# Scores in one block, and the counting and placing of a group one step later, in a vision-transformer layer

### What does this kernel compute?

```python
h = concat([cls, patches @ W.T + b]) + pos_embedding     # 32 x 37 x 256
n = layernorm(h)
q, k, v = heads(n @ Wq + bq), heads(n @ Wk + bk), heads(n @ Wv + bv)   # 16 heads of 16
att = softmax(causal(q @ k.T / 4))
y = (att @ v) @ Wo + bo
h = h + layernorm(y) * gamma + beta
n2 = layernorm(h)
prob = softmax(n2 @ switch_w + switch_b)                 # 8 experts
e = argmax(prob)                                         # one expert for each token
h = h + max(prob) * (gelu(n2 @ w1[e] + b1[e]) @ w2[e] + b2[e])
```

### What does the change do?

The scores of a group are one function without halves: four masks, then the products of the four strips in turn, and the first two banks are reported after the sixth of eight products. On ScalarE all sixteen exponentials stand together and the route exponential behind them. Counting (TensorE), ranks and slots (VectorE), the scatter (GpSimd) and the row write (SyncE) of group t-4 move from step t to step t+1. Embedding a row group waits until the rows six groups earlier have been copied away.

```diff
--- before.py
+++ after.py
@@ -382,8 +382,8 @@
                 if t == 3:
                     sp.wait_ge(b1_copied, 1)
                     sp.dma_start(b1_dram.rearrange("e (f n) -> (e f) n", n=P), b1_turned).then_inc(b1_written, 16)
-                if runs(t, 4):
-                    write_rows(t - 4, place)
+                if runs(t, 5):
+                    write_rows(t - 5, 1 - place)
 
             for t in range(GROUPS - 2):
                 step(t, t % 2)
@@ -392,7 +392,8 @@
             for t in range(GROUPS - 2, LAST):
                 if runs(t + 1, 0):
                     load_patches(t + 1)
-                write_rows(t - 4, t % 2)
+                write_rows(t - 5, (t - 5) % 2)
+            write_rows(G, G % 2)
 
             def load_w1(q):
 
@@ -455,11 +456,12 @@
                     fill_payload(t - 4, place)
                 if runs(t, 1):
                     add_beta(t - 1)
-                if runs(t, 4):
-                    scatter_ids(t - 4, place)
+                if runs(t, 5):
+                    scatter_ids(t - 5, 1 - place)
 
             def finish():
 
+                scatter_ids(G - 3, 1)
                 fill_payload(G - 2, 0)
                 fill_payload(G - 1, 1)
                 scatter_ids(G - 2, 0)
@@ -636,11 +638,9 @@
                 if runs(t, 4):
                     copy_normed2T(t - 4)
                 if runs(t, 1):
-                    softmax(t - 1, (0, 1))
+                    softmax(t - 1, range(4))
                 if runs(t, 4):
                     route_numer(t - 4)
-                if runs(t, 1):
-                    softmax(t - 1, (2, 3))
 
             def finish():
 
@@ -774,21 +774,20 @@
                              start=(k == 0), stop=(k == KE - 1))
                 ins.then_inc(v_made, 1)
 
-            def score(g, half):
-
-
-                if half == 0:
-                    pe.wait_ge(k_copied, g + 1)
-                for r in (2 * half, 2 * half + 1):
+            def score(g):
+
+                pe.wait_ge(k_copied, g + 1)
+                for r in range(4):
                     if later(g):
                         pe.wait_ge(probsT_made, 4 * g - 3 + r)
                     mm(scores[r][0:T, 0:4 * T], ident_b, causal, start=True, stop=False, skip_group_check=True)
                 for c in range(KE):
                     two = slice(2 * c * T, 2 * (c + 1) * T)
-                    for r in (2 * half, 2 * half + 1):
+                    for r in range(4):
                         ins = mm(scores[r][0:T, two], qT[32 * r:32 * r + 32, c * T:(c + 1) * T],
                                  kT[32 * r:32 * r + 32, two], start=False, stop=True, skip_group_check=True)
-                ins.then_inc(scored, 1)
+                        if c == 1 and r % 2 == 1:
+                            ins.then_inc(scored, 1)
 
             def turn_probs(g):
                 for r in range(4):
@@ -859,6 +858,8 @@
             def step(t, place):
                 if runs(t, 0) and not (isinstance(t, int) and t == 1):
                     embed(t)
+                if runs(t, 5):
+                    count(t - 5)
                 if isinstance(t, int) and t == 0:
                     embed(1)
                     pe.wait_ge(embed_loaded, 16 * EMBED_LOADS)
@@ -891,7 +892,7 @@
                 if runs(t, 4):
                     turn_normed2(t - 4, place, t - 4)
                 if runs(t, 1):
-                    score(t - 1, 0)
+                    score(t - 1)
                 if early:
                     turn_normed(t)
                     turn(p_b1, b1_sb[:, :], ident[:, :]).then_inc(b1_turn, 1)
@@ -899,14 +900,11 @@
                     route(t - 4)
                 if runs(t, 2):
                     project_out(t - 2)
-                if runs(t, 1):
-                    score(t - 1, 1)
-                if runs(t, 4):
-                    count(t - 4)
 
             def finish():
 
 
+                count(G - 3)
                 turn_probs(G)
                 weigh(G, (G + 1) % 2)
                 turn_inverse(G)
@@ -1038,6 +1036,8 @@
             def embed_rows(g):
 
                 dve.wait_ge(embedded, g + 1)
+                if later(g, IN_FLIGHT):
+                    dve.wait_ge(payload_copied, 2 * (g - IN_FLIGHT) + 2)
                 v.tensor_tensor(hidden_of(g), p_h, position_sb[0:T, :], ALU.add) \
                     .then_inc(hidden_made, 1)
 
@@ -1205,6 +1205,8 @@
             def step(t, place):
                 if runs(t, 0):
                     embed_rows(t)
+                if runs(t, 5):
+                    place_rows(t - 5, 1 - place)
                 if runs(t, 2):
                     invert(t - 2)
                 if runs(t, 0):
@@ -1234,19 +1236,13 @@
                     d_row_moments(t - 3)
                 if runs(t, 1):
                     find_top(t - 1, 0)
+                    find_top(t - 1, 1)
+                if runs(t, 2):
+                    attention_rows(t - 2)
                 if runs(t, 4):
                     pick(t - 4)
                 if runs(t, 2):
-                    attention_rows(t - 2)
-                if runs(t, 1):
-                    find_top(t - 1, 1)
-                if runs(t, 4):
-                    rank_rows(t - 4, place)
-                if runs(t, 2):
                     row_stats(1, attn[0:T, :], attn_made, t - 2, c_stats)
-                if runs(t, 4):
-                    keep_own_rank(t - 4)
-                    set_slots(t - 4, place)
                 if runs(t, 2):
                     row_moments(1, t - 2, c_stats, c_moments)
                 if t == 1:
@@ -1280,6 +1276,7 @@
             dve.wait_ge(dve_ready, 3)
             def finish():
 
+                place_rows(G - 3, 1)
                 invert(G)
                 widen_inverse(G)
                 inverse_deviations(GROUPS + 1)
```

### Where does the old version spend its time?

The page is one execution under the profiler, slowest core; times in us unless marked ns, Lnnn a source line. Parts: engine busy times, 40 slices in busy tenths (PEclk is TensorE's granted clock), DMA queues, the critical chain, the costliest instruction groups (busy, mean ns, idle before and its releaser), DMA issues.

```text
span 333.5 us, 7655 instructions
## 1 busy us (share of the span) xinstructions
PE 273.8 (82%) x2505; PEld 181.4 (54%) x2505; DVE 205.9 (62%) x688; ACT 176.6 (53%) x597; POOL 88.2 (26%) x114
## 2 busy tenths in 40 slices
PE   8579999999999999997863150879999989999960
PEld 7357788787787786875542150235444434444430
DVE  1555676887888878877578704236655755468540
ACT  1028778788687697784711202446444654357420
POOL 0010001032130330321202114553555445453211
PEclk9799999999999999996555585699999999999996
DMA  7683773761450644100000115686676566766200
GB/s 232 207 317 127 300 296 114 308 195 39 160 179 26 190 161 164 30 17 14 16 18 23 29 30 157 222 259 216 198 238 196 161 183 230 222 194 213 70 18 16
DMA packets 17715, 49.88 MB, mean 150 GB/s; under 512 B 2987, under 2 KB 3529, under 8 KB 15629
## 3 DMA queue, kind: packets, MB, share of 16 engines
q1 hardware_dynamic: 13452, 37.82, 33.7%
q0 software_dynamic: 4224, 11.58, 11.4%
HBM read 45.38 MB, written 4.03 MB: 148 GB/s over the span
## 4 chain that ended last, share of the span: by engine, by line
PE 53%; ACT 13%; DMA 12%; DVE 8%; issue 6%; SPq 3%; another core or an unknown queue 2%; POOL 0%; ACTq 0%; DVEq 0%; POOLq 0%
PE bank L962 11%; PE bank L981 10%; ACT arena L590 10%; PE bank L789 5%; DMA ids_dram<-token_now,slot 4%; PE bank L762 4%; DMA b_sb<-in_b_dram 3%; PE bank L741 3%; PE bank L798 3%; PE bank L773 3%; PE bank L993 2%; PE bank L822 2%; PE bank L830 2%; PE bank L785 2%
## 5 line engine op out<-in xcount | busy, mean ns | idle before, releaser
L590 ACT ACTIVATE arena<-bank,top 111x111 f32<-111x111 f32 x176 | 59.4, 385 | 18.8 <-DVE top L1102 18.8
L981 PE MATMUL bank<-arena 128*32 128x256 f32 x528 | 49.8, 382 | 3.3 <-issue 2.6
L962 PE MATMUL bank<-expert_weights,arena 128*32 x88 | 41.9, 619 | 4.1 <-issue 1.6
L981 PE MATMUL bank<-expert_weights,arena 128*32 x176 | 43.9, 381 | 0.8
L962 PE MATMUL bank<-arena 128*32 128x512 f32 x264 | 42.1, 619 | 0.0
L590 ACT ACTIVATION_READ_ACCUMULATOR arena<-bank,top 111x1 f32 x176 | 42.0, 239 | 0.0
L675 ACT ACTIVATE arena<-expert_weights 128x1024 f32 x22 | 23.2, 1061 | 33.2 <-remote 29.2
L668 ACT ACTIVATE arena<-expert_weights 128x1024 f32 x22 | 23.2, 1057 | 28.1 <-DMA rows_dram<-arena 13.6
L1390 DVE COPY arena<-expert_weights 128x1024 f32 x22 | 15.5, 702 | 32.9 <-remote 24.2
L451 POOL DMA_INDIRECT ids_dram<-token_now,slot x11 | 15.3, 1387 | 74.0 <-DVE slot L1189 40.5
L1102 DVE TENSOR_REDUCE top<-bank 111x4 f32<-111x444 f32 x44 | 25.2, 614 | 11.5 <-PE bank L789 11.5
(11 more groups left out here) (129 smaller groups left out, 539.6 us busy)
## 6 DMA issues: line engine op xcount, KB each, us to landing
expert_weights<-in_experts_dram SPq DMA_DIRECT2D x16, 1024.0 KB, 7.8
arena<-in_experts_dram SPq DMA_DIRECT2D x22, 512.0 KB
arena<-in_patches_dram SPq DMA_DIRECT2D x10, 333.0 KB, 5.6
rows_dram<-arena SPq DMA_DIRECT2D x11, 222.9 KB
arena<-in_w_embed_dram SPq DMA_DIRECT2D x3, 256.0 KB, 3.6
arena<-in_w_qk_dram SPq DMA_DIRECT2D x1, 512.0 KB
arena<-in_rows_dram SPq DMA_DIRECT2D x1, 512.0 KB, 4.8
arena<-in_masks_dram SPq DMA_DIRECT2D x1, 344.3 KB
```

The source lines that it names most:

```text
L590: ins = nc.scalar.activation(probs[0:T, n * T:(n + 1) * T], scores[r][0:T, j * T:(j + 1) * T], ACT.Exp, bias=top[0:T, n:n + 1], accum_out= ...
L962: ins = mm(p_hidden[half][rows_of(strip), :], xT[:, k * P + strip * STRIP:k * P + (strip + 1) * STRIP], w1, start=(k == 0), stop=(k == KE ...
L981: ins = mm(p_ffn[q % 2][rows_of(strip), 0:EMBED], hT[:, f * P + strip * STRIP:f * P + (strip + 1) * STRIP], w2, start=(f == 0), stop=(f == ...
```

### How long did it take before?

| what | before |
|---|---|
| median of 3 runs | 333.33 us (330.83 to 334.44) |
| the profiled execution, its time | 335.3 us |
| the profiled execution, its span | 333.5 us |
| mean granted TensorE clock | 0.903 |
| busy: PE, VectorE, ScalarE, GpSimd | 273.8, 205.9, 176.6, 88.2 us |

### What happened to the run time?

The edit cost 2.1% of the run time.

| | before | after |
|---|---|---|
| median | 334.39 us (10 runs) | 341.19 us (10 runs) |
| ratio after to before, 95% interval | | 1.0206 (1.0159 to 1.0253) |
| span of the profiled execution | 333.5 us | 339.9 us |
| PE busy, VectorE busy, ScalarE busy | 273.8, 205.9, 176.6 us | 263.0, 200.7, 176.6 us |

The kernel is slower by 2.1%, or 6.8 us by the medians.

A forecast was written before the change was run, and what follows sets the result against it. The prediction took a loop through ScalarE and VectorE as the bound: seven steps at +1.2 us, about +8 us, less a 2.0 us wait in the last step, net +6 us. It gave 339.5 us, range 334.5 to 344 us.

The forecast's parts named there:

- the loop through ScalarE and VectorE: Steps from the sixth on: exponentials, reciprocal, normalised rows, masks, scores and maxima bound each step, about 13.3 us.
- four masks instead of two: Scores: the first maxima wait 0.54 us for the pair, some 0.37 us more at the pace of their starts.
- TensorE's order: Alternative bound: if it sets the step, ten steps at 0.9 us saved give about 325 us; faster by over 1%: 0.12.
- the late ranks: VectorE: the reciprocal comes after the route exponential, 0.28 us, and ranks and slots, 0.8 us: about 1.1 us more.
- four strips run in the time of two: TensorE's scores: four strips in the 1.01 us that two take would win up to 0.9 us a step.
- these terms make +1.2 us a step: Each routing step: late ranks +1.1, exponentials without the route exponential -0.3, later maxima +0.4 us.
- only seven steps pay: Seven steps carry the late ranks, each +1.2 us, so about +8 us.
- 2.0 us wait for the second half of the scores: Last step of attention: the exponentials stood 2.0 us waiting for these scores, and that wait goes.
- row writes and scatters have slack: Row writes and scatters, made one step later, have most of a step of slack.
- The sum: Whole kernel: seven steps give about +8 us, the last step's 2.0 us wait goes, net +6 us.

The follow-up runs named there:

- The block alone: Kernel before with only the scores in one block (four masks, four strips in turn, ahead of routing and projecting): 338.91 us, ratio 1.0141 (1.0074 to 1.0207).
- the later placing alone: Kernel after with scores in halves and VectorE's order of maxima, picking and attention rows as before: 339.39 us, ratio 1.0107 (1.0037 to 1.0177).

### Why was the prediction right or wrong?

The prediction was 339.5 us, slower; measured were 341.2 us, 2.1% over the kernel before. The main cause is that the loop through ScalarE and VectorE that sets the step became longer: a routing step went from 13.32 to 14.01 us. Its largest piece is the later placing. It puts ranks and slots, and with them the wait for the route exponential, between the last sum of the softmax and the reciprocal with which the loop begins again (0.03 us apart before, 1.07 after). The scores in one block add 0.38 us in every step, because the first maxima wait for four masks instead of two. The exponentials, with the route exponential gone from among them, give back 0.27 us, and a shorter VectorE chain 0.48.

- That the loop through VectorE and not TensorE's order bounds the steps: right. With only the scores put in one block TensorE was busy 0.73 us less in a step, and the step rose by 0.4 us; with TensorE's instructions unchanged and GpSimd's addition in the kernel before cut to one column it fell by 0.40 us.
- That the late ranks cost 1.1 us a step, work that was hidden before: right, 1.04 us. Moving only the route exponential back between the second and the third strip of the exponentials took the steps from 14.01 to 13.30 us and the kernel to 335.95 us, 1.0037 (0.9996 to 1.0077) of the kernel before; keeping it behind, but taking the ranks out of its wait, gave 13.15 us a step and 1.0031 (0.9974 to 1.0089). Either of these takes the slowdown back to where it can't be told from none.
- That four masks instead of two delay the first maxima by some 0.37 us: right, 0.38 us. The block alone made the kernel 1.4% slower (0.7 to 2.1); its steps explain some 2 us of that, and the rest stays open. That four strips run in the time of two was right too: 16 instructions in 1.02 us, eight in 1.01. The Trainium skill, TensorEngine Tiling (Array Packing), section Tiling Modes, says that different tiles can load weights and multiply in parallel; the trace agrees with these two numbers. The time saved gave nothing, as TensorE did not set the step.
- That these terms make +1.2 us a step: the step of the sum that failed. It was 0.69 us by the medians. The chain from the reciprocal to the second normalised rows was taken as fixed, and it shrank from 4.49 to 4.01 us. Its third operation had taken 0.58 us beside GpSimd's copy and addition and took 0.17 us once these had moved. The kernel before with the addition cut to one column shows the cause: 0.17 us, and steps of 12.92 us. The Trainium skill, SBUF — State Buffer, section Who interferes with whom, says that a VectorE operation in a two-port mode and a GpSimd operation block each other for a whole instruction; the trace agrees in that the operation ends at 97.52 us and the addition at 97.49, and no run here shows the mode that the operation was in.
- That only seven steps pay: too few. The block costs 0.38 us in the steps without routing as well (12.83 against 12.45 us in the second).
- That the last step would lose a 2.0 us wait for the second half of the scores: the wait went, as said, and the step fell from 16.29 to 14.50 us, but the wait came with a low clock. From the first exponential to the last sum that step took 7.85 us before, at a granted clock of 0.63, and 5.73 with the block alone at 0.60; with the scores still in halves, but a clock of 0.98, it took 5.47 us with the later placing alone, and the step 12.45. The block alone brought the step to 14.93 us, so it gives about 1.4 us there at low clock, and most of the long step went with the low clock.
- That row writes and scatters have slack: right. GpSimd waited 5.33 us for a row write to land before its copy, and no step waited for that copy. One scatter did cost time in another way: it held an operation of VectorE for 0.48 us (last section).
- Not foreseen: TensorE's clock was low for some 1.6 us' worth in one early step. That the total came out near is in part luck. The sum had about +8 us for the seven routing steps, and the profile has +6.0 there, of which 0.8 are one step with other causes; the +2.3 us of the two steps before them stood nowhere in the sum.

How much of the measured 6.8 us is clock in runs that were not profiled stays open: each profile shows its own execution only.

### What carries over to other kernels?

An operation may wait for its inputs where its engine has nothing urgent behind it; put the same operation ahead of the first instruction of the loop that sets the step, and its wait becomes everybody's. Before moving work, ask for each instruction what it waits for last, and whether that producer has itself been moved later. And a busy share of 99% does not make an engine the bound: shorten one other engine's chain a little, and see whether the step follows.

### What was not expected of the hardware?

- GpSimd, with 2.8 us of work in a step of 13.3, took 0.4 us from six of the seven routing steps by an addition that fell on one of VectorE's operations; cutting that addition to one column gave it back. The first routing step, in which nothing fell together, took 12.91 us with the whole addition and 12.92 with one column.
- The granted clock dropped from 1.00 to 0.50 in the midst of the steps where TensorE had just waited: 0.89 us for VectorE in the kernel with the later placing alone, whose step then took 18.57 instead of 13.7 us. In the same step of the kernel after a wait of 0.90 us left it at 1.00; what decides was not found.
- In one routing step of the kernel after the third operation took 0.65 us again and the step 14.82 us. GpSimd was then issuing its scatter, which ended as the operation did (103.61 and 103.57); in the step before it took 0.17 us while a scatter was being issued too. The difference is where in the 1.38 us of the scatter the operation begins: 0.30 us into it in the step before, and 0.69 us here, where VectorE was 0.34 us late. In the profiles of all seven kernels, the 24 operations of this form (TENSOR_SCALAR, 111x3) that began in a scatter's first 0.49 us took 0.17 to 0.20 us; the 15 that began 0.69 to 1.05 us into it took 0.39 to 0.75, and 13 of these ended 0.03 or 0.04 us before the scatter. The 20 operations of the same size with two inputs (SCALAR_TENSOR_TENSOR) that began as late took 0.15 or 0.16 us. Why is not shown.
